# Maxima over partitions by VectorE transposes and a TensorE product of ones, low halves of h on GpSimd, x in pairs of pieces, four split blocks

### What is the reference?

```python
h    = conv1d(x, weight, K=9, groups=4, padding=4) + cond @ c_weight.T [:, :, None] + bias[None, :, None]
y    = h @ W_base.T + b_base                       # h: (32, 128, 2048), W_base: (2048, 2048)
z    = einsum('bth,erh->bter', h, lora_A[active])  # 4 active of 16 experts, rank 8
lg   = (h @ router_W.T + router_b)[..., active]
alpha = softmax(log(domain_prior[active] + 1e-12) + lg)
out  = x + y + einsum('bteo,bte->bto', einsum('bter,eor->bteo', z, lora_B[active]) * 2, alpha)
```

### What does the change do?

GpSimd's `partition_all_reduce` goes. In its place the values of 128 partitions stand in a column of `bt`, VectorE transposes it in blocks of 32 by 32 and takes the maximum of each row (`spread`), so that four partitions hold a maximum of 32 each. TensorE multiplies by a matrix of ones (`bound`), which gives every partition the sum of the four maxima, an upper bound, and VectorE reads it from PSUM (`take`). The maxima of the first x piece and of the convolution's weights go into that product from all partitions, without a transpose. GpSimd makes the low halves of h, and the high halves too for sample 0. The pieces of samples 1 to 3 are loaded, scaled and staged in pairs (`STEPS`), with one scale for a sample. Four blocks of W are split rather than three. Y has two PSUM buffers rather than three. A unit makes its 16 products with the low half of h last. The order of the work in every engine's queue is new, and the small loads are issued in another order: those of `cw` and `ctx` go from ScalarE's queue to the head of SP's. The diff is cut to its core:

```diff
-NSPLIT = 3
+NSPLIT = 4
...
-GROUPS = [(0, 1), (1, 2), (2, 4), (4, 8), (8, 12), (12, 16)]
-GROUP_OF = {n: i for i, (a, b) in enumerate(GROUPS) for n in range(a, b)}
+STEPS = [(0, 1), (1, 2), (2, 3), (3, 4), (4, 6), (6, 8), (8, 10), (10, 12), (12, 14), (14, 16)]
...
-        Y = [ctx.enter_context(nc.psum_tensor(f"Y{i}", [P, COL], F32)) for i in range(3)]
-        C = [ctx.enter_context(nc.psum_tensor(f"C{i}", [P, R * 64], F32)) for i in range(4)]
+        Y = [ctx.enter_context(nc.psum_tensor(f"Y{i}", [P, COL], F32)) for i in range(2)]
...
+        BOUNDS = ["c", "x0", "x1", "x23", "q", "s1", "s2", "w0", "w1", "s3", "w2", "w3", "w4", "ab", "w5"] \
+            + ["w6", "w7", "w8", "z"] + [f"w{b}" for b in range(9, NOB)]
+        B_AT = {k: i + 1 for i, k in enumerate(BOUNDS)}
...
+            nc.gpsimd.memset(bt[:, :, :], 0.0).then_inc(b_zeroed, 1)
...
-            def max_w(b):
-                pool.wait_ge(w_sum, b + 1)
-                nc.gpsimd.partition_all_reduce(wa[:, b:b + 1], wm[:, b, 0:1], P, ABSMAX).then_inc(w_allmax, 1)
...
+            def low_h(s):
+                nc.gpsimd.tensor_tensor(h_part(1, s), h_staged(s), h_part(0, s), ALU.subtract).then_inc(h_lo, 1)
...
+            for s in range(4):
+                pool.wait_ge(staged, s + 1)
+                nc.gpsimd.tensor_copy(h_part(0, s), h_staged(s)).then_inc(h_hi0, 1)
+                pool.wait_ge(h_hi0, s + 1)
+                low_h(s)
...
+            for s in range(4, NSTEP):
+                pool.wait_ge(h_hi, s - 3)
+                low_h(s)
...
+            sum_sample(2)
+            high_x(6)
+            sum_w(0)
+            high_h(4)
+            high_w(0)
+            high_h(5)
+            high_x(7)
+            sum_w(1)
+            sum_sample(3)
+            high_h(6)
+            add_bias(0)
+            high_x(8)
+            high_h(7)
+            high_w(1)
+            high_x(9)
+            sum_w(2)
             high_w(2)
+            high_h(8)
+            add_bias(1)
             sum_w(3)
-            add_bias(0)
-            add_bias(1)
+            high_h(9)
+            high_w(3)
             add_bias(2)
-            high_w(3)
+            add_bias(3)
...
+            def spread(key, first, n=1):
+                dve.wait_ge(ready, B_AT[key] - 1)
+                link(nc.vector.transpose(btT[:, 0:n, :], bt[:, first:first + n, :]))
+                nc.vector.tensor_reduce(bm[:, first:first + n], btT[:, 0:n, :], AX.X, ALU.max).then_inc(ready, 1)
+            def take(key, inv, first, n=1):
+                dve.wait_ge(bounded, B_AT[key])
+                invert(inv, sums_of(key, first, n)).then_inc(taken, 1)
+                dve.wait_ge(taken, B_AT[key])
+            def scale_x(c, n, key):
+                take(key, xi[:, c:c + n], BX + c, n)
+                scale(xs[:, c:c + n], xi[:, c:c + n]).then_inc(x_scale, 1)
...
+            def spread_w(b):
+                dve.wait_ge(x_sum, W_SUM[b])
+                spread(f"w{b}", BW + b)
             def scale_w(b):
                 c = slice(b, b + 1)
-                dve.wait_ge(w_allmax, b + 1)
-                exponent(we[:, c], wa[:, c])
-                link(invert(wi[:, c], wa[:, c]))
+                take(f"w{b}", wi[:, c], BW + b)
                 scale(ws[:, c], wi[:, c]).then_inc(w_scale, 1)
-                link(undo(wu[:, c], we[:, c]))
+                dve.wait_ge(w_scale, b + 1)
+                link(invert(wu[:, c], ws[:, c]))
...
             dve.wait_ge(in_cw, 16)
-            nc.vector.tensor_reduce(cm[:, 0:1], cw_sb[:, :], AX.X, ALU.max, apply_absolute_value=True)
-            nc.vector.tensor_reduce(cm[:, 1:2], cw_sb[:, :], AX.X, ALU.add, apply_absolute_value=True).then_inc(c_max, 1)
+            nc.vector.tensor_reduce(bm[:, BC:BC + 1], cw_sb[:, :], AX.X, ALU.max, apply_absolute_value=True).then_inc(ready, 1)
+            dve.wait_ge(b_zeroed, 1)
+            nc.vector.tensor_reduce(bt[:, BC, 0:1], cw_sb[:, :], AX.X, ALU.add, apply_absolute_value=True)
+            take("c", cu[:, 0:1], BC)
+            scale(cs[:, 0:1], cu[:, 0:1]).then_inc(c_scale, 1)
...
+            stage(0)
+            low_x(4)
+            stage(1)
+            stage(2)
+            low_x(5)
+            dve.wait_ge(x_sum, 7)
+            spread("s2", BS + 2)
+            stage(3)
+            scale_x(5, 1, "s2")
+            spread_w(0)
+            scale_h(1)
+            stage(4)
+            scale_w(0)
+            low_x(6)
+            stage(5)
+            low_w(0)
+            scale_h(2)
+            low_x(7)
+            stage(6)
+            spread_w(1)
+            dve.wait_ge(x_sum, 11)
+            spread("s3", BS + 3)
+            scale_w(1)
+            scale_x(6, 1, "s3")
             leave(0)
+            stage(7)
+            low_w(1)
+            low_x(8)
+            scale_h(3)
+            low_x(9)
+            spread_w(2)
+            stage(8)
+            scale_w(2)
             leave(1)
+            low_w(2)
+            spread_w(3)
+            stage(9)
+            scale_w(3)
+            leave(2)
+            low_w(3)
...
+            def bound(key, first, n=1):
+                pe.wait_ge(ready, B_AT[key])
+                if B_FREE[key]:
+                    pe.wait_ge(taken, B_FREE[key])
+                nc.tensor.matmul(sums_of(key, first, n), ones[:, :], bm[:, first:first + n], start=True, stop=True).then_inc(bounded, 1)
+            def bound_w(b):
+                bound(f"w{b}", BW + b)
...
+                pe.wait_ge(h_hi0, 4)
+                pe.wait_ge(h_hi, 2 if ts[1] == 2 else 6)
+                if u >= 2:
+                    pe.wait_ge(y_free, u - 1)
+                o = Y[u % 2][:, of(ts)]
                 for kb in range(KB):
                     if kb % HKB == 0:
                         pe.wait_ge(w_lo, 2 * b + kb // HKB + 1)
                     hh = h16[:, 0, kb, ts[0]:ts[1], :].rearrange("p t c -> p (t c)")
-                    hl = h16[:, 1, kb, ts[0]:ts[1], :].rearrange("p t c -> p (t c)")
                     w0, w1 = W16[:, b % WS, 0, kb * P:(kb + 1) * P], W16[:, b % WS, 1, kb * P:(kb + 1) * P]
                     nc.tensor.matmul(o, w0, hh, start=kb == 0, stop=False)
                     if z:
                         next(z)
-                    nc.tensor.matmul(o, w0, hl, start=False, stop=False)
-                    if z:
                         next(z)
-                    my = nc.tensor.matmul(o, w1, hh, start=False, stop=kb == KB - 1)
+                    nc.tensor.matmul(o, w1, hh, start=False, stop=False)
                     if z:
                         next(z)
                         next(z)
+                    if beside and kb in beside:
+                        beside[kb]()
+                pe.wait_ge(h_lo, 6 if ts[1] == 2 else 10)
+                for kb in range(KB):
+                    hl = h16[:, 1, kb, ts[0]:ts[1], :].rearrange("p t c -> p (t c)")
+                    my = nc.tensor.matmul(o, W16[:, b % WS, 0, kb * P:(kb + 1) * P], hl, start=False, stop=kb == KB - 1)
                 my.then_inc(y_done, 1)
...
+            bound("c", BC)
+            bound("x0", BX)
+            conv(0)
             pe.wait_ge(cond_spread, 1)
             for t in range(NT):
-                mm = nc.tensor.matmul(Z[:, t * P:(t + 1) * P], condb[:, t, :], ctx_in[:, NT:NT + P], start=True, stop=True)
+                mm = nc.tensor.matmul(X[:, t * P:(t + 1) * P], condb[:, t, :], ctx_in[:, NT:NT + P], start=True, stop=True)
             mm.then_inc(ctx_made, 1)
-            for n in range(8):
-                conv(n)
+            conv(1)
+            pe.wait_ge(ready, B_AT["q"])
+            pe.wait_ge(taken, B_FREE["q"])
+            nc.tensor.matmul(sums_of("q", BQ, 4), ones[:, :], q4[:, :], start=True, stop=True).then_inc(bounded, 1)
+            conv(2)
+            conv(3)
+            bound("s1", BS + 1)
+            conv(4)
+            conv(5)
+            conv(6)
+            bound("s2", BS + 2)
+            conv(7)
+            bound_w(0)
+            conv(8)
+            conv(9)
+            pe.wait_ge(ctx_left, 1)
             unit(0)
-            for n in range(8, 12):
-                conv(n)
+            bound_w(1)
+            conv(10)
+            bound("s3", BS + 3)
+            conv(11)
             unit(1)
-            for n in range(12, 16):
-                conv(n)
-            for u in range(2, 2 * NSPLIT + 1):
-                unit(u)
+            conv(12)
+            bound_w(2)
+            conv(13)
+            unit(2)
+            conv(14)
+            bound_w(3)
+            conv(15)
+            unit(3)
+            bound_w(4)
+            unit(4)
+            unit(5)
+            bound("ab", BA, 3)
+            bound_w(5)
+            unit(6)
+            unit(7)
             z = z_products()
+            pe.wait_ge(taken, B_AT["w5"])
             pe.wait_ge(a_lo, EA + 1)
-            pe.wait_ge(ctx_left, 1)
-            unit(LAST[4], z)
-            unit(LAST[5], z)
-            unit(LAST[6])
```

(186 more changed lines are left out.)

355 lines of the change are left out of this document (142 added, 213 removed).

### Where does the old version spend its time?

One profiled execution on the slowest core, in us unless ns is written; L12 is line 12 of the kernel. 1 busy time (PEld: TensorE's weight loads), 2 busy tenths in 40 slices (PEclk: granted clock), 3 DMA queues, 4 the chain that ended last, 5 costly groups with the idle time before them and its releaser, 6 DMA issues.

```text
span 267.7 us, 3903 instructions; the slowest of 8 cores (265.2 to 267.7 us)
## 1 busy us (share of the span) xinstructions
PE 218.1 (81%) x1500; PEld 135.2 (50%) x1500; DVE 144.0 (54%) x417; ACT 114.0 (43%) x155; POOL 15.9 (6%) x38
## 2 busy tenths in 40 slices
PE   0303975059849939999999999999999999999995
PEld 0203964038738828885455544444444444444484
DVE  2006888970980665198474338637648665353040
ACT  0500778860660281238985533904463373050000
POOL 0012001010000002501100000000000000000000
PEclk9999999658968968999999999999999999999999
DMA  6881688969004004460444404044463762011011
GB/s 150 203 280 21 114 240 152 260 206 263 12 0 157 2 6 158 108 207 0 159 140 176 148 11 157 1 157 120 125 225 121 237 189 86 0 40 42 0 42 39
DMA packets 10627, 31.81 MB, mean 119 GB/s; under 512 B 1488, under 2 KB 2128, under 8 KB 8464
## 3 DMA queue, kind: packets, MB, share of 16 engines
q1 hardware_dynamic: 9360, 29.40, 35.7%
q10 hardware_dynamic: 1008, 1.08, 2.2%
q0 software_dynamic: 240, 1.09, 1.6%
HBM read 27.36 MB, written 4.19 MB: 118 GB/s over the span
## 4 chain that ended last, share of the span: by engine, by line
PE 66%; DVE 18%; issue 11%; ACT 4%; POOL 1%; DVEq 0%; POOLq 0%; ACTq 0%
PE Y L826 21%; PE Y L832 20%; PE Y L829 20%; DVE hs L542 4%; DVE xh L534 3%; DVE W L562 2%; DVE h L548 2%; ACT W L410 2%; PE C L777 1%; PE C L841 1%; PE Z L807 1%; ACT h L393 1%; DVE xres L580 1%; ACT junk L383 1%; ACT xh L389 1%
## 5 line engine op out<-in xcount | busy, mean ns | idle before, releaser
L826 PE MATMUL Y<-h,W 128*128 128x512 f16 (+1 forms) x320 | 111.1, 347 | 22.7 <-DVE W L562 22.3
L829 PE MATMUL Y<-h,W 128*128 128x512 f16 (+1 forms) x320 | 111.2, 347 | 0.0
L832 PE MATMUL Y<-h,W 128*128 128x512 f16 (+1 forms) x320 | 111.0, 347 | 0.0
L410 ACT ACTIVATE W<-raw,ws 128x1024 f16<-128x1024 f32 x32 | 34.9, 1138 | 57.1 <-DVE ws L504 46.3
L826 PEld LDWEIGHTS Y<-h,W 128*128 128x128 f16 x320 | 32.4, 101 | 44.9 <-issue 23.4
L562 DVE SCALAR_TENSOR_TENSOR W<-raw,ws,W 128x1024 f16<-128x1024 f32 x32 | 39.7, 1282 | 18.3 <-ACT W L410 18.2
L832 PEld LDWEIGHTS Y<-h,W 128*128 128x128 f16 x320 | 32.5, 101 | 25.5
L829 PEld LDWEIGHTS Y<-h,W 128*128 128x128 f16 x320 | 32.4, 101 | 25.3
L580 DVE SCALAR_TENSOR_TENSOR xres<-Y,yinv,xres 128x128 f32<-128x128 f32 x64 | 18.4, 345 | 49.2 <-PE Y L832 48.0
L777 PE MATMUL C<-T,xh 128*128 128x128 f16 (+1 forms) x384 | 34.3, 253 | 12.4 <-DVE xh L655 10.8
L777 PEld LDWEIGHTS C<-T,xh 128*128 128x128 f16 x384 | 31.0, 101 | 15.7 <-DVE T L653 11.1
(11 more groups left out here) (112 smaller groups left out, 105.7 us busy)
## 6 DMA issues: line engine op xcount, KB each, us to landing
raw<-wt SPq DMA_DIRECT2D x16, 1024.0 KB, 5.6
xf<-xc SPq DMA_DIRECT2D x16, 258.0 KB, 4.7
xres<-xr SPq DMA_DIRECT2D x16, 256.0 KB, 6.0
out<-xres SPq DMA_DIRECT2D x15, 256.0 KB, 3.3
T<-tconv ACTq DMA_DIRECT2D x2, 384.0 KB, 9.4
out<-xres SPq DMA_DIRECT2D x2, 128.0 KB, 2.2
cw_sb<-cw ACTq DMA_DIRECT2D x1, 144.0 KB, 4.3
ctx_in<-ctx_w ACTq DMA_DIRECT2D x1, 66.0 KB, 9.0
```

What stands on the lines that cost most here:

```text
L410: nc.scalar.activation(w_half(W16[:, b % WS, 0, :], half), w_half(raw[:, b % RAW, :], half), ACT.Copy, scale=ws[:, b:b + 1]).then_inc(w_hi, 1)
L826: nc.tensor.matmul(o, w0, hh, start=kb == 0, stop=False)
L829: nc.tensor.matmul(o, w0, hl, start=False, stop=False)
L832: my = nc.tensor.matmul(o, w1, hh, start=False, stop=kb == KB - 1)
```

### How fast was the old version?

| | us |
|---|---|
| median of 3 runs | 269.79 (269.68 to 269.93) |
| profiled execution, own time | 269.54 |
| profiled execution, span of the slowest core | 267.7 (all cores: 265.2 to 267.7) |
| PE busy | 218.1 (81%) |
| DVE busy | 144.0 (54%) |
| ACT busy | 114.0 (43%) |
| POOL busy | 15.9 (6%) |

### Faster or slower?

The edit cost 0.56% of the run time.

The changed kernel takes 271.37 us (median of 4 executions, 270.23 to 271.95) against 269.74 us for the kernel before: a ratio of 1.0056, 95% interval 1.0032 to 1.0079. It is 0.6% slower, where 253 us was forecast. In some executions of the experiments pairs of cores ran at a granted clock of about 0.84 to 0.88 and took some 27 us longer, so that there only executions and cores without this are compared.

A forecast was written before the change was run, and what follows sets the result against it. TensorE was taken to bound the kernel once blocks of W are ready, but in the first 100 us VectorE and ScalarE, and first GpSimd's maximum, hold it back. Sum: 269.8 - 12 - 5 = 253 us, range 244 to 262 us.

The forecast's parts named there:

- First step: Head of the kernel: without GpSimd's maximum in the first scale, the first convolution starts at about 12 us, gaining 12 us.
- Second step: TensorE's waits for low halves of W, 22.3 us in all: an estimated 5 us of them gained, net.
- Three new waits: TensorE's queue, blocks 1 to 3: bounds issued just ahead of convolutions cause waits of 4 to 5 us, partly filled.
- Third step: Last 170 us: the small products of ones cost TensorE perhaps 1 us; the written sum has no term for it.
- The way named as the strongest to the other side: Products of ones and two Y buffers make 12 later blocks wait 2 us each: 24 us added, 277 us; slower 0.06.
- the last part: The last 170 us of the kernel, claimed to stay bound by TensorE.
- The fourth split block: Among the waits ahead of blocks 1 to 3: a fourth half block fills part of three waits of 4 to 5 us.

### Why was the prediction wrong?

**Main cause.** The change brings the first convolution forward from 24.16 to 11.32 us. But in front of the units that multiply samples 0 and 1 by blocks 1, 2 and 3 of W, TensorE still stands idle, for 5.9, 8.2 and 7.2 us, until the low half of the block is ready. These waits were to shrink; all waits for W came to 22.1 us, against 22.3 us before, and other waits and busy time took the head start (they are added up below). What makes the waits for W is the order of VectorE's and ScalarE's queues, not their load. Ahead of blocks 2 and 3 VectorE takes the bound of the block only after it has staged the pieces convolved last, and makes the low half of W only after the read-out of the unit before, which itself waits for a bias that ScalarE adds behind a high half of W and one of h. Ahead of block 1 ScalarE makes the high half of W only behind a high half of h, which waits for that staging. With nothing changed but this order (GpSimd's low halves, the products of ones, two Y buffers and four split blocks all stayed), the waits for W fell from 22.1 to 2.7 us and the kernel from 271.4 to 258.5 us, a ratio of 0.958 (0.956 to 0.960) to the kernel before.

**First step, 12 us won at the head: right in size.** The convolution was put at about 12 us and started at 11.32 us. Waits of TensorE ahead of it fell from 22.1 to 11.0 us. What ended last was to be the load of T and ScalarE's scaling; ScalarE had scaled the first half of T by 8.72 us, and TensorE's last wait, 1.05 us, was for VectorE's high half of x, behind the load of x. So the closeness of the time is in part luck.

**Second step, 5 us won net of the 22.3 us of waits for W: this is the step that failed.** Three new waits of 4 to 5 us each were expected ahead of blocks 1 to 3, since the bound of a block is issued in TensorE's queue just ahead of one or two convolutions, and a fourth half block was to fill part of them. The waits came, but as 5.9, 8.2 and 7.2 us, 21.3 us and not 12 to 15 us. The place of the bound in TensorE's queue is not what makes them: it stayed where it was when only VectorE's and ScalarE's order was changed, and there they were none, 1.1 and 1.2 us. The half block that was to fill part of them brought a round of its own, with one of these waits, and the old waits ahead of blocks 1 and 2, 4.8 us each, were not won: they had grown. Only the wait ahead of block 0, 12.7 us, went down to 0.8 us within its unit, and waits of 7.3 us in all among the convolutions ahead of it came instead, where there had been 1.6 us.

All waits after the head came to 32.5 us, against 24.5 us before: 8.0 us lost where 5 us were to be won. The waits for W have no part in these 8.0 us (22.1 against 22.3 us). They are the 7.3 us, of which 5.3 us wait for VectorE's staging, and 3.1 us of waits for bounds of W, less 2.2 us of old ones. Waits of 7.3 us or more in the same places stood in every variant that was run; what would remove them was not tried. VectorE was relieved of 11.1 us of low halves of h and had no use for them in the stretches in question, for there it was busy only 2.1 and 2.3 of 10 us; its busy time in all stayed, 144.0 us before and 144.4 us after.

**Third step, products of ones at perhaps 1 us: right in size, but not in the sum.** There are 26 of them, recorded at about 0.17 us each, but the products behind them begin before they end: without them the stretches in which TensorE is busy add up to 220.1 us, not 221.3 us. That is 1.2 us. Busy TensorE as a whole rose by 3.2 us, for which the sum had no term; what makes up the other 2.0 us was not worked out. Together: 11.1 us less at the head, 8.0 us more in later waits and 3.2 us more of busy time, which leaves nothing of the gain.

**The way named as the strongest to the other side did not happen.** It had the twelve later blocks wait 2 us each, for the products of ones and with two Y buffers. In the stretch from 140 to 200 us TensorE is busy for 59.86 of 60 us, as the forecast had it for the last part. Its last wait ends at 121.96 us, so the loss lies ahead of that.

**The fourth split block** was counted as filling. From the start of the unit for block 2 to the end the changed kernel needs 16.1 us more than the kernel before; 4.0 us of this are two convolutions that the kernel before had done by then, 7.2 us the wait ahead of the fourth half block, and 2.6 us two waits for bounds. Yet with three split blocks alone, and the last two convolutions put ahead of the unit for block 2, the kernel took 277.7 us: TensorE then reached sooner what needs the experts' row numbers and their gathered rows, and waited there 5.4 and 4.8 us. With these worked out and gathered early as well, three blocks took 265.8 us (the two waits were 2.3 us and none), and four 271.6 us. So with early gathers the fourth block costs about 6 us, by two executions against one, and where they are late it hides them.

**GpSimd beside VectorE** was not in the prediction. With GpSimd's low halves of h made small (the rest of them left at zero), the low halves of W took 1281 ns in the mean, not 1411 ns, and the cores some 2.6 us less by their medians; waits of 7.5 and 7.2 us ahead of blocks 2 and 3 stayed. It is a small part of the loss. The Trainium skill, "SBUF — State Buffer", section "Who interferes with whom", says that a VectorE instruction with two SBUF inputs contends with a GpSimd instruction that reads SBUF, and calls the pair of ports that the two engines share an exclusive lock. The trace agrees: the low half that started at 45.26 us took 3.15 us, and ended 1.07 us after the GpSimd instruction that had started ahead of it, at 44.67 us for 2.67 us. Three more low halves of W that ran into a GpSimd instruction, at 43.36, 60.52 and 80.30 us, took 1.98 to 2.13 us, and each ended 1.08 us after it.

**What the gain could have been.** With the low halves of W first and the gathers early, GpSimd's low halves, the products of ones and four split blocks all in place, one execution took 247.4 us. So the forecast of 253 us was within reach of the change's parts; the order of the queues and the place of the gathers stood in between. How much of the 24 us each single move of an instruction is worth was not tried.

### What carries over to other kernels?

Time won at the head of a kernel is kept only if the engines behind it can hand it on. Before it is counted, follow one round of the next stage through each engine's queue, and look for work that waits ahead of the instruction on which the next product hangs. Where several engines were each less than half busy in a stretch, making one of them faster bought little here (2.6 us, with VectorE's low halves of W no longer slowed by GpSimd); the order of the queues bought 12.9 us. And a wait that is removed uncovers the next one: with the low halves of W first, 10 of some 19 us came back behind the experts' row numbers and gathers until those were moved too.

### What was not expected of the hardware?

A product of ones with one column is recorded as busy for about 0.17 us, but the product behind it began 0.03 us after its start where nothing was waited for (72.09 and 72.12 us). One step from VectorE's maximum through TensorE back to VectorE was short as well: the maximum of x ended at 10.02 us (9.33 + 0.69) and the scale was begun from PSUM at 10.31 us. The path itself cost little; its place in the queues did.

TensorE restarted slowly after these waits, in the kernel before as in the changed one. In the changed kernel the granted clock was 0.87 and 0.89 in the stretches from 70 to 80 and 90 to 100 us and 0.62 from 80 to 90 us; its products of 256 columns followed each other at 0.21 us in the first 5 us after the wait of 8.23 us, which is the lower of its two levels (1.2 GHz), and at 0.11 us after that (2.4 GHz). With W first, unit 2 began after a wait of 1.07 us and its first product took 0.27 us, not 0.37 us. So a wait cost more than its own length: the same products kept TensorE busy for 221.3 us in the changed kernel, 219.7 us with the low halves of W first and 216.9 us with the gathers early as well, at mean granted clocks of 0.943, 0.965 and 0.979 on the cores traced.
